# A shorter lead of the maxima over the scores, and the row writes dealt out anew between two queues

### What does this kernel compute?

```python
q, k = _rope(q), _rope(k)
scores = jnp.einsum('bhic,bhjc->bhij', q, k) / np.sqrt(HD)
attn = jax.nn.softmax(scores, axis=-1)
out = jnp.einsum('bhij,bhjc->bhic', attn, v)
...
x = x + _L0_attn_a_ref(_layernorm(x, axis=-1), ...)
x = x + _L0_ffn_ref(_layernorm(x, axis=-1), ...)
x = x + _L0_attn_b_ref(_layernorm(x, axis=-1), ...)
x = x + _L0_ffn_ref(_layernorm(x, axis=-1), ...)
```

### What does the change do?

ROW_LEAD becomes 9 in place of 10. SyncE writes the high parts for both halves of the partitions, as soon as the high part is there; GpSimd writes the low parts for both. SyncE's write for a head stands behind the keys of the head five further on, not six. Semaphores count by part, not by side.

```diff
-LEAD, ROW_LEAD = PER_HEAD + 2, PER_HEAD + 6
+LEAD, ROW_LEAD = PER_HEAD + 2, PER_HEAD + 5
...
             def write_rows(h):
-                sp.wait_ge(nmax_split, h + 1)
-                for k in range(MPARTS):
-                    sp.dma_start(*row_write(h, 1, k)).then_inc(rows_landed[1][h % 2], 16)
-
-            for h in range(PE_STACKED, H + 6):
+                sp.wait_ge(nmax_high, h + 1)
+                for half in range(HALVES):
+                    sp.dma_start(*row_write(h, half, 0)).then_inc(rows_landed[0][h % 2], 16)
+
+            for h in range(PE_STACKED, H + 5):
                 if h < H:
                     stack_k(sp, h, 1)
-                if h >= FIRST_ROW_HEAD + 6:
-                    write_rows(h - 6)
+                if h >= FIRST_ROW_HEAD + 5:
+                    write_rows(h - 5)
...
-                        for half in range(HALVES):
-                            pool.wait_ge(rows_landed[half][h % 2], (h - FIRST_ROW_HEAD) // 2 * MPARTS * 16)
+                        for part in range(MPARTS):
+                            pool.wait_ge(rows_landed[part][h % 2], (h - FIRST_ROW_HEAD) // 2 * HALVES * 16)
...
-                    for k in range(MPARTS):
-                        pool.dma_start(*row_write(h, 0, k)).then_inc(rows_landed[0][h % 2], 16)
+                    for half in range(HALVES):
+                        pool.dma_start(*row_write(h, half, 1)).then_inc(rows_landed[1][h % 2], 16)
...
                 if j == 0 and h >= FIRST_ROW_HEAD:
-                    for half in range(HALVES):
-                        pe.wait_ge(rows_landed[half][h % 2], ((h - FIRST_ROW_HEAD) // 2 + 1) * MPARTS * 16)
+                    for part in range(MPARTS):
+                        pe.wait_ge(rows_landed[part][h % 2], ((h - FIRST_ROW_HEAD) // 2 + 1) * HALVES * 16)
```

More of the change, by code:

```diff
@@ L292, in build @@
         sel_loaded = sem("sel_loaded")
-        rows_landed = [[sem(f"rows_landed_{side}_{n}") for n in range(2)] for side in "ab"]
+        rows_landed = [[sem(f"rows_landed_{part}_{n}") for n in range(2)] for part in ("high", "low")]
         q_stacked = sem("q_stacked")
```

### What did one profiled run look like?

How to read it: one execution, slowest core, us unless ns; L and a number is a source line. 1 busy time by engine, 2 the same in 40 slices (tenths; PEclk the granted TensorE clock), 3 DMA queues, 4 the chain that set the end, 5 groups by cost and what they waited for, 6 DMA issues and landing times.

```text
span 163.7 us, 3642 instructions; the slowest of 8 cores (162.4 to 163.7 us)
## 1 busy us (share of the span) xinstructions
PE 148.3 (91%) x1313; PEld 68.9 (42%) x1313; DVE 128.5 (79%) x253; ACT 112.9 (69%) x229; POOL 83.3 (51%) x169
## 2 busy tenths in 40 slices
PE   7999899987887999998999999998888899999882
PEld 2345554342322333433433333322234475678652
DVE  0889988887779999899999999993011677999764
ACT  3198667458942979888799798998977483515251
POOL 8936877955066665774787874344000001657200
PEclk9999999999999999999999999999999999999999
DMA  3791014546333444312430220000000000000001
GB/s 108 199 310 35 7 46 113 93 74 65 53 51 42 54 52 49 47 14 42 53 25 9 21 24 7 1 5 3 0 4 0 0 4 0 2 0 0 0 4 34
DMA packets 9963, 6.75 MB, mean 41 GB/s; under 512 B 6858, under 2 KB 8028, under 8 KB 9940
## 3 DMA queue, kind: packets, MB, share of 16 engines
q1 hardware_dynamic: 7480, 5.10, 14.3%
q0 software_dynamic: 2464, 1.40, 8.9%
HBM read 3.38 MB, written 0.33 MB: 23 GB/s over the span
## 4 chain that ended last, share of the span: by engine, by line
PE 58%; DVE 22%; ACT 14%; issue 4%; DVEq 0%
DVE mpart L1020 15%; PE psum L1516 11%; PE psum L1459 8%; PE psum L1498 8%; ACT probs L782 7%; PE psum L1265 6%; PE psum L1685 3%; PE psum L1679 3%; PE psum L1321 3%; ACT probs L704 2%; PE psum L1347 2%; PE psum L1301 2%; PE psum L1302 2%; PE psum L1573 1%; PE psum L1640 1%
## 5 line engine op out<-in xcount | busy, mean ns | idle before, releaser
L782 ACT ACTIVATE probs<-psum 128x512 f32<-128x512 f32 x128 | 69.7, 598 | 14.7 <-PE psum L1498 12.0
L1020 DVE TENSOR_REDUCE mpart<-psum 128x1 f32<-128x1024 f32 x64 | 74.9, 1218 | 5.0 <-PE psum L1459 5.0
L1516 PE MATMUL psum<-probs,v 128*32 128x256 f32 x512 | 40.0, 390 | 1.1 <-ACT acc_sb L790 1.1
L1459 PE MATMUL psum<-kst,qst 50*128 50x512 bf16 x128 | 25.0, 387 | 1.5 <-DVE mpart L1020 0.8
L402 POOL DMA_DIRECT2D kst<-k_parts x42 | 23.9, 579 | 0.3 <-POOL k_parts L497 0.3
L1498 PE MATMUL psum<-qst,kst 50*128 50x256 bf16 x224 | 21.9, 270 | 1.7 <-ACT probs L782 1.0
L527 POOL DMA_DIRECT2D qst<-nmax_row x28 | 16.3, 586 | 4.1 <-POOL nmax_row L524 4.1
L1459 PEld LDWEIGHTS psum<-kst,qst 50*128 50x128 bf16 x128 | 6.2, 93 | 26.9 <-issue 16.6
L1516 PEld LDWEIGHTS psum<-probs,v 128*32 128x32 f32 x512 | 10.8, 108 | 14.1 <-issue 9.7
L1265 PE MATMUL psum<-acc_sb 128*128 128x512 bf16 x38 | 13.3, 471 | 2.2 <-DVE acc_sb L955 1.2
L522 POOL CAST nmax_row<-nmax 128x2 bf16<-128x2 f32 x14 | 2.6, 184 | 24.3 <-DVE nmax L1027 24.3
(11 more groups left out here) (215 smaller groups left out, 220.9 us busy)
## 6 DMA issues: line engine op xcount, KB each, us to landing
x<-in_x SPq DMA_DIRECT2D x4, 256.0 KB, 5.6
w_late<-in_w_late SPq DMA_DIRECT2D x1, 832.0 KB, 5.9
kst<-k_parts SPq DMA_DIRECT2D x14, 48.0 KB
kst<-k_parts POOLq DMA_DIRECT2D x14, 48.0 KB, 2.7
kst<-k_parts SPq DMA_DIRECT2D x14, 32.0 KB
kst<-k_parts POOLq DMA_DIRECT2D x14, 32.0 KB, 2.8
qst<-nmax_row POOLq DMA_DIRECT2D x28, 0.5 KB, 2.1
qst<-nmax_row SPq DMA_DIRECT2D x28, 0.5 KB, 2.0
```

The costliest lines, as they stand in the source:

```text
L782: act.activation(probs[:, (h // 2) % 2, h % 2, KT_ITEM * g:KT_ITEM * (g + 1), :].rearrange("p t n -> p (t n)"), bank(n % SLOTS), ACT.Exp, ...
L1020: dve.tensor_reduce(mpart[:, h % 2, qt, n:n + 1], max_banks(use), AX_X, ALU.max).then_inc(max_taken, 1)
L1459: last = pe.matmul(max_banks(use)[:, half * CHUNK:(half + 1) * CHUNK], qst[a:b, h, own], kst[a:b, h, n * CHUNK:(n + 1) * CHUNK], start=Tru ...
L1516: last = pe.matmul(acc_strips(pair)[STRIP * s:STRIP * (s + 1), :], v32[:, t, 2 * pair + e, :], probs[:, pair % 2, e, t, :], start=(it == 0 ...
```

### How fast was the old version?

| what | before |
|---|---|
| median of 3 runs | 166.48 us (166.18 to 166.68) |
| the profiled execution | 165.52 us, span 163.7 us on the slowest core |
| TensorE busy | 148.3 us, 91% |
| VectorE busy | 128.5 us, 79% |
| ScalarE busy | 112.9 us, 69% |
| GpSimd busy | 83.3 us, 51% |
| maxima on VectorE (L1020) | x64, 74.9 us |
| exponentials on ScalarE (L782) | x128, 69.7 us |

### Faster or slower?

Change in run time: +1.8%.

The change made the kernel slower. Four timings gave a median of 169.0 us (168.01 to 170.08) against 166.33 us before (four timings, 165.81 to 166.68); the ratio is 1.0182, 95% interval 1.0138 to 1.0226. The profiled execution took 168.01 us, with a span of 166.2 us on the slowest core. In the series of the experiments two executions, 187.59 and 181.91 us, had the cores of one die at a granted clock of 0.79 to 0.89: the ratios leave them out, the medians count them.

A forecast was written before the change was run, and what follows sets the result against it. TensorE and VectorE nearly in step through the maxima, then score matmuls and exponentials set the pace. Stalls of 2.1 us less some 0.4 us absorbed, against 1.16 us gained: about 0.5 us slower, 167.0 us, range 165.2 to 168.0.

The forecast's parts named there:

- The waits: VectorE's turns behind third maxima wait for GpSimd's division: 0.9 us at the third turn, 1.2 us at the fourth.
- The absorption: Of 2.1 us of VectorE stalls at the turns, some 0.4 us is absorbed; VectorE has hardly any idle time afterwards.
- The gain: Behind the last maximum, 10 quanta of scores and products become 9, a gain of 1.16 us.
- The strongest way to the other side: At both stalls, two banks let TensorE run on, VectorE catches up, whole quantum kept: 165.3 us; faster had chance 0.30.
- The row writes: SyncE's rows go out one head of keys earlier and should land in time; no cost given.

### Why the forecast had the direction right and the size wrong

The main cause of the slowdown: with the lead at 9 the turn of a pair stands behind a head's third maximum, and there VectorE waits for GpSimd's division of the previous pair, which stands behind GpSimd's key copies. The profile has the waits, 0.99 and 1.28 us; with the division moved ahead of the key copies they are gone, and the stretch from the first maximum to the residual behind the attention falls from 104.9 to 102.8 us, 2.1 us. A second cost is the place of the turn itself, 1.2 us, which the forecast did not have.

- **The waits: right.** The forecast was 0.9 and 1.2 us at the third and fourth turn, none at the others, from the end of the division and the end of the third maximum in the trace of before. The profile shows 0.99 and 1.28 us there and no other.
- **The absorption: too large.** The forecast let 0.4 us of the stalls be absorbed. Of 0.99 + 1.28 = 2.27 us, 2.1 us came back when they were removed, so about 0.2 us had been absorbed. VectorE had hardly any idle time to give: on core 0 of the kernel before it was busy 24.76 of the 25 us between 85 and 110 us of the span. Part of each wait covered the time in which TensorE multiplies the next maximum: behind these two turns that maximum started 0.36 us after the turn's start with the wait, and 0.57 us without it.
- **The gain: right in the net, not in its parts.** The forecast was 1.16 us for the quantum behind the last maximum. With the turns put back behind the fourth maximum and the lead left at 9, the stretch is 101.6 us against 102.7 us before, 1.1 us less, and the kernel took 165.31 us against 165.71 us. But 1.6 us came back behind the last maximum (17.2 us against 18.8), and the last maximum came 0.5 us later behind the first (84.4 us against 83.9), and the forecast had only 1.16 us for the one and nothing for the other. That the net meets it is partly luck; where the 0.5 us come from was not traced.
- **The term that was missing: the place of the turn itself, 1.2 us.** The sum charged the turn's move with the wait for the division alone, and this is the step that failed. With the division moved ahead of the key copies the kernel still took 166.37 us against 165.71 us, and the stretch is 102.8 us against the 101.6 us with the turns back in place; VectorE waits for a division in neither. The timelines of VectorE show three things behind it. First, from a turn's start to the next maximum VectorE took 0.37 us before, and 0.52 us behind a third maximum:

Before:

```profile
101.25 0.23 DVE L1035 TENSOR_REDUCE o_sum<-psum 128x36 f32<-128x72 f32 x1
...
101.62 4.60 DVE L1020 TENSOR_REDUCE mpart<-psum 128x1 f32<-128x1024 f32 x4
```

With the division early:

```profile
100.02 0.23 DVE L1035 TENSOR_REDUCE o_sum<-psum 128x36 f32<-128x72 f32 x1
...
100.54 1.23 DVE L1020 TENSOR_REDUCE mpart<-psum 128x1 f32<-128x1024 f32 x1
...
110.06 0.23 DVE L1035 TENSOR_REDUCE o_sum<-psum 128x36 f32<-128x72 f32 x1
...
110.58 1.23 DVE L1020 TENSOR_REDUCE mpart<-psum 128x1 f32<-128x1024 f32 x1
```

TensorE may multiply the next maximum only when VectorE has taken the one ahead of the turn. Behind a fourth maximum VectorE joins the head's four results in that time; behind a third it stands idle. Over the five turns that lie between maxima in both kernels the same timelines add 0.15 to 0.21 us each, some 0.9 us. Second, the sixth turn came behind the last of all maxima before, and now comes ahead of it, another 0.52 us. Against the kernel with the turns back in place less of this is left, as that kernel waits at some of these points too. The four maxima ahead of its fifth turn take 4.80 us there (core 2), where four take 4.62 us elsewhere:

```profile
95.42 4.80 DVE L1020 TENSOR_REDUCE mpart<-psum 128x1 f32<-128x1024 f32 x4
...
100.33 0.23 DVE L1035 TENSOR_REDUCE o_sum<-psum 128x36 f32<-128x72 f32 x1
...
100.71 4.62 DVE L1020 TENSOR_REDUCE mpart<-psum 128x1 f32<-128x1024 f32 x4
```

Counted from the first maximum of one head to that of the next, between these two kernels, the first, third and fourth turn cost 0.18 to 0.20 us each, the second and the fifth 0.03 to 0.04 us, and the sixth 0.39 us, together 1.0 us. Third, another 0.3 us lie in five small instructions that VectorE runs between maxima (L1001 to L1011) and that now meet GpSimd's work at another point (last section). This makes the 1.4 us by which the last maximum came later with the early division (85.8 us behind the first) than with the turns back in place (84.4 us); some 0.2 us of it comes back behind the maxima. The 1.2 us are measured by the two kernels; how they divide is read from the timelines and was not tried by runs.

Together: 2.1 us of stalls, plus 1.2 us for the place, less 1.1 us for the quantum, make 2.2 us, the difference that the traces show. Of the 1.7 us by which this is more than the 0.5 us forecast, the place of the turn is 1.2 us and the absorption 0.4 us. The timed medians differ by 2.7 us, with an interval of the ratio of 1.4 to 2.3%, so the range given, 165.2 to 168.0 us, was too low even for the lowest of the timings, 168.01 us. Part of what the median has beyond the sum, 0.5 us, goes with the granted clock. In two of the four timings, 169.70 and 170.08 us, two cores each had 0.987 to 0.99, and the slowest core, with spans of 167.9 and 168.3 us, was one of them; in the other two, 168.01 and 168.29 us, every core had 0.997 or more and no span was above 166.5 us. How much of the 0.5 us this explains, the timings do not show.

- **The strongest way to the other side, two banks of maxima that let TensorE run on through the stalls while VectorE catches up: wrong.** The turn takes one of the two banks, so at every turn TensorE falls back into step with VectorE. With the division early, the chain of waits around the last turn has 3.50 us of three maxima on VectorE, and then TensorE's last maximum 0.05 us behind them. And 2.1 of the 2.27 us of stalls came back when they were removed, so VectorE had not caught up.
- **The row writes: right.** The kernel before with nothing but the row writes dealt out anew took 165.77 us against 165.71 us, no difference. In the changed kernel SyncE's write for the first head with such rows was issued at 45.80 us of the span, where it was 48.81 us before, and TensorE's one wait of 0.2 us for rows is gone.

The wait is one for issue time, not for data. GpSimd spent 1.20 us on two row writes and 1.70 us on three key copies ahead of the division of the fourth turn. The Trainium skill, page "DMA: Bandwidth & Descriptors", section "SWDGE vs HWDGE vs iDMA", says that the descriptors of a DMA issued from GpSimd are computed by a program on one of its cores; the trace agrees so far, as these issues occupy GpSimd for 0.57 to 0.60 us each. The same page, section "Issuing engines are not separate DMA queues", calls the time to initiate a DMA usually small relative to the DMA itself; here the three copies held GpSimd for 1.70 us while one landed in 2.6 to 2.7 us, and those 1.70 us were on the path that set the end.

### What carries over to other kernels?

When one number shifts two streams of work against each other, list everything that hangs on the slots of the old order: the division that a reduction waits for, the small instruction that fills the time of a refill, the item that stood behind the last of its kind. Price each at its new place, and give a move its own term even where the wait beside it is already counted. Here a second shift that put the turn back into its slot turned a loss of 1.8% into a gain of 0.46%, and an engine that is 50% busy held up one with hardly any idle time, because the one result that was waited for stood last in its queue.

### What was not expected of the hardware?

The issue of the same three key copies took longer on SyncE's queue than on GpSimd: 2.22 us against 1.69 us in the changed kernel, SyncE first:

```profile
65.76 2.22 SPq L402 DMA_DIRECT2D kst<-k_parts  x3
```

GpSimd:

```profile
66.24 1.69 POOL L402 DMA_DIRECT2D kst<-k_parts  x3
```

Each writes its own half of the partitions, of the same size. Over the whole kernel the medians of 42 such copies each are 735 ns on SyncE and 578 ns on GpSimd. The Trainium skill, page "DMA: Bandwidth & Descriptors", section "SWDGE vs HWDGE vs iDMA", calls setup from SyncE faster; for the issue of these copies the trace shows the other order, and for the row writes of 0.5 KB no difference (medians of 564 ns on SyncE and 562 ns on GpSimd in the changed kernel).

Some small VectorE instructions took longer beside one of GpSimd. On core 0 of the kernel before, L1001 runs beside GpSimd's addition L556:

```profile
73.53 0.77 POOL L556 TENSOR_TENSOR xa<-x,w_late 128x256 f32<-128x256 f32 x1
...
73.59 0.80 DVE L1001 TENSOR_SCALAR h_out<-const,h_den 128x128 f32<-128x128 f32 x1
...
74.31 0.28 DVE L1003 TENSOR_TENSOR h_out<-h_sums,const 128x128 f32<-128x128 f32 x1
```

On core 0 of the changed kernel it is L1003:

```profile
73.52 0.48 DVE L1001 TENSOR_SCALAR h_out<-const,h_den 128x128 f32<-128x128 f32 x1
...
73.86 0.76 POOL L556 TENSOR_TENSOR xa<-x,w_late 128x256 f32<-128x256 f32 x1
...
73.93 0.85 DVE L1003 TENSOR_TENSOR h_out<-h_sums,const 128x128 f32<-128x128 f32 x1
```

With the turns back in place the times are those of before (0.82 and 0.28 us), with the early division nearly those of the changed kernel (0.47 and 0.83 us). That the addition is the cause was not tried by itself.
